# Two DMA queues for the two halves of a broadcast in a feature-interaction kernel

### What is the reference?

```python
x0 = e                                     # (1024, 39, 16), gathered from 39 tables
z0 = einsum('bid,bjd->bdij', x0, x0).reshape(B, D, 39 * 39)
cur0 = relu(einsum('bdk,kl->bld', z0, W0))             # 128 maps
next_h, direct0 = split(cur0, 2, axis=1)               # 64 + 64
z1 = einsum('bid,bjd->bdij', x0, next_h).reshape(B, D, 39 * 64)
cur1 = relu(einsum('bdk,kl->bld', z1, W1))
z = sum(concatenate([direct0, cur1], axis=1), axis=-1)
h = concatenate([z, dense_ctx], axis=1)
h = maximum(h @ W_top1 + b_top1, 0); h = maximum(h @ W_top2 + b_top2, 0); y = h @ W_top3
...
```

### What does the change do?

SyncE now issues the lower half of each group alone. ScalarE issues the upper half on its own DMA queue, at fixed places in its list: `x2 x3 x4` are the groups of this tile, `x5 x6` groups 0 and 1 of the next one. Each half has its own semaphores, and the multiply waits for both.

```diff
-ACT_ORDER = "r0 C T y r1 q0 q1 r2 q2 M r3 q3 S N H"
+ACT_ORDER = "r0 x2 C T y r1 x3 q0 q1 r2 x4 q2 M r3 x5 q3 S N H x6"
 DVE_ORDER = "m0 m1 w0 D m2 C w1 m3 w2 S m4 w3"
 SP_ORDER = "x0 x1 s x2 x3 x4"
...
-        spread = [sem(f"spread{n}") for n in range(NX)]
+        spread = [[sem(f"spread{h}_{n}") for n in range(NX)] for h in range(2)]
...
+        def spread_x(engine, t, k, h):
+
+            u = QUADS * t + k
+            if u >= NX:
+                before, quad = divmod(u - NX, QUADS)
+                if quad < SPLIT:
+                    engine.wait_ge(low_ready, split_until(before, quad) + 1)
+                else:
+                    engine.wait_ge(whole_done, before + 1)
+            else:
+                engine.wait_ge(w1_ready, 1)
+            if k == 0 or u < NX:
+                engine.wait_ge(x_stored[t % RING], 16 * (t // RING + 1))
+            src = x_dram[t % RING, h, QUAD * k:QUAD * k + QUAD, :].rearrange("n c -> (n c)")
+            engine.dma_start(xz[h * NEXT:h * NEXT + NEXT, u % NX, :],
+                             src.partition_broadcast(NEXT)).then_inc(spread[h][u % NX], 16)
...
-                for h in range(2):
-                    sp.dma_start(xz[h * NEXT:h * NEXT + NEXT, u % NX, :],
-                                 src[h].partition_broadcast(NEXT)).then_inc(spread[u % NX], 16)
...
-                        spread_x(t, k)
+                        spread_x(sp, t, k, 0)
...
-                dve.wait_ge(spread[u % NX], 32 * (u // NX + 1))
+                for h in range(2):
+                    dve.wait_ge(spread[h][u % NX], 16 * (u // NX + 1))
...
+                    if kind == "x" and inside(t + k // QUADS) and t >= -1:
+                        spread_x(act, t + k // QUADS, k % QUADS, 1)
```

### Where does the old version spend its time?

The page is one execution under the profiler, slowest core; times in us unless marked ns, Lnnn a source line. Parts: engine busy times, 40 slices in busy tenths (PEclk is TensorE's granted clock), DMA queues, the critical chain, the costliest instruction groups (busy, mean ns, idle before and its releaser), DMA issues.

```text
span 952.2 us, 8171 instructions
## 1 busy us (share of the span) xinstructions
PE 798.3 (84%) x2894; PEld 518.7 (54%) x2894; DVE 702.0 (74%) x381; ACT 494.1 (52%) x525; POOL 514.8 (54%) x316
## 2 busy tenths in 40 slices
PE   1047989979889898989889898989899898999876
PEld 1024656556556565656556565556556565556554
DVE  2003888787878779887778869787788869887884
ACT  1025565556555465556655475555555475646431
POOL 6778888888888888884588808884000000000000
PEclk9998999999999999999999999999999999999989
DMA  5036999998999999998899998998899988998990
GB/s 169 7 72 128 211 201 209 207 209 183 187 210 209 184 189 212 212 211 180 184 209 210 202 196 184 209 210 185 190 217 219 204 187 188 219 221 178 220 216 15
DMA packets 39292, 177.46 MB, mean 186 GB/s; under 512 B 11150, under 2 KB 16638, under 8 KB 18644
## 3 DMA queue, kind: packets, MB, share of 16 engines
q1 hardware_dynamic: 29268, 174.37, 86.5%
q0 software_dynamic: 9984, 2.58, 2.4%
HBM read 174.27 MB, written 2.63 MB: 186 GB/s over the span
## 4 chain that ended last, share of the span: by engine, by line
DVE 29%; DMA 27%; PE 23%; issue 11%; ACT 6%; POOL 4%; SPq 1%; DVEq 0%; ACTq 0%
DMA xz<-x_dram 26%; DVE zl L320 14%; DVE xz L312 11%; PE psum L524 7%; PE psum L536 6%; POOL rows L297 4%; PE psum L554 3%; ACT zh L401 3%; PE psum L546 2%; PE psum L565 2%; PE psum L574 2%; DVE cur_sum L337 1%; DVE direct_sum L337 1%; SPq L246 1%; PE psum L513 1%
## 5 line engine op out<-in xcount | busy, mean ns | idle before, releaser
L297 POOL DMA_INDIRECT rows<-tbl_dram,ids_all x312 | 514.6, 1649 | 139.9 <-issue 94.2
L312 DVE TENSOR_TENSOR xz<-xz,hid 128x2048 f32<-128x2048 f32 x160 | 365.0, 2288 | 90.8 <-DMA xz<-x_dram 74.2
L320 DVE TENSOR_TENSOR zl<-xz,zh 128x2048 fp32r<-128x2048 f32 x128 | 292.5, 2285 | 57.2 <-ACT zh L401 57.1
L401 ACT CAST zh<-xz 128x2048 fp32r<-128x2048 f32 x128 | 243.8, 1904 | 118.0 <-DVE xz L312 117.2
L536 PE MATMUL psum<-zh,wh 128*128 128x512 f32 x512 | 208.8, 408 | 28.7 <-ACT zh L401 28.7
L524 PE MATMUL psum<-z,w 112*128 112x512 f32 x448 | 213.4, 602 | 0.5 <-ACT z L393 0.5
L536 PE MATMUL psum<-zh,wl 128*128 128x512 f32 x512 | 204.9, 400 | 0.0
L546 PE MATMUL psum<-zl,wh 128*128 128x512 f32 x512 | 160.0, 435 | 50.8 <-DVE zl L320 50.8
L546 PEld LDWEIGHTS psum<-zl,wh 128*128 128x128 f32 x512 | 95.6, 193 | 104.7 <-DVE zl L320 70.3
L393 ACT ACTIVATE z<-psum 112x1024 f32<-112x1024 f32 (+1 forms) x128 | 114.1, 917 | 68.8 <-PE psum L513 68.8
L536 PEld LDWEIGHTS psum<-zh,wh 128*128 128x128 f32 x512 | 98.9, 193 | 56.7 <-ACT zh L401 19.6
(11 more groups left out here) (41 smaller groups left out, 269.0 us busy)
## 6 DMA issues: line engine op xcount, KB each, us to landing
xz<-x_dram SPq DMA_DIRECT2D x320, 512.0 KB, 8.8
rows<-tbl_dram,ids_all POOLq DMA_INDIRECT x312
x_dram<-xrows SPq DMA_DIRECT2D x32, 80.0 KB
xz<-w_dram SPq DMA_DIRECT2D x1, 1024.0 KB, 7.8
top<-top_dram SPq DMA_DIRECT2D x2, 512.0 KB, 9.4
w<-w0a_dram SPq DMA_DIRECT2D x1, 392.0 KB, 3.8
xz<-w0b_dram SPq DMA_DIRECT2D x1, 392.0 KB, 4.4
xz<-sel_dram SPq DMA_DIRECT2D x1, 358.3 KB
```

Source lines behind the costliest of these rows:

```text
L297: pool.indirect_dma_start(rows[:, b % 2, f * DIM:(f + 1) * DIM], None, tables[f], bass.IndirectOffsetOnAxis(ap=ids_all[:, b, f:f + 1], axis=0)
L312: dve.tensor_tensor(z, z, hid[:, t % RING:t % RING + 1, :].to_broadcast([P, QUAD, COLS]), ALU.mult).then_inc(multiplied, 1)
L320: dve.tensor_tensor(zl[:, s % NZ, :], xz[:, u % NX, :], zh[:, s % NZ, :].bitcast(F32), ALU.subtract).then_inc(low_ready, 1)
L401: act.copy(zh[:, s % NZ, :], xz[:, u % NX, :]).then_inc(rounded, 1)
```

### How fast was the old version?

| | |
|---|---|
| median of 3 runs | 955.35 us |
| profiled execution, its own time | 954.34 us |
| its span in the trace | 952.2 us |
| PE busy (matmul) | 798.3 us, 84% |
| DVE busy | 702.0 us, 74% |
| ACT busy | 494.1 us, 52% |
| POOL busy | 514.8 us, 54% |
| hardware DMA queue q1 | 174.37 MB, 86.5% of 16 engines' span |
| chain that ended last, by engine | DVE 29%, DMA 27%, PE 23%, issue 11%, ACT 6% |
| multiply (line 312) idle, waiting for `xz<-x_dram` | 74.2 us in 54 waits |

### What was expected?

The transfers were taken as the tight part, 27.0 us a tile; late upper halves made loops of 28.6 us, 33.6 with the tower. +0.8 us for 25 tiles and +4.5 for 7 gave about 52 us: 1008 us, range 965 to 1050.

### Did it help?

Run time went up by 6.9%.

The changed kernel takes 1024.05 us (median of 4 runs, 1013.49 to 1029.80) against 955.04 us (median of 4): 69 us more. The ratio, 1.0688 with a 95% interval of 1.0602 to 1.0774, leaves out the longest of the four, 1029.80 us, which counts as a slow execution and is the one that was profiled, with a span of 1027.7 us. So the differences between the two profiles, 75.5 us of span, are a little larger than those between the medians.

A forecast was written before the change was run, and what follows sets the result against it.

The forecast's parts named there:

- the loop closes: Group 1's upper half: second multiply to third subtraction's end, late issue and landing repeat every 28.6 us against 27.0 a tile.
- the 15.6: On VectorE, from a tile's second multiply to the end of its third subtraction: 535.5 - 519.95 = 15.6 us.
- the 4.4 of the best case: Landing of group 1's upper half once relieved of the queue: 4.4 us at best against 8.7.
- The sum: Over all tiles, the late issues add about 52 us, with ScalarE's time for issuing on top.
- the spread over the tiles: TensorE's backlog before the last Relu shrinks when VectorE runs later, so +0.8 us for 25 tiles, +4.5 for 7.
- The tower's loop of 33.6 us: In the tile with the tower, group 1's issue is 13.6 us late: 15.6 + 13.6 + 4.4 = 33.6 us.
- The strongest way to the other side: Two queues write x's halves together and faster, 2.88 us waits vanish, below 27.0 us a tile; about 925 us; faster 0.17.
- ScalarE's issuing time: ScalarE's time spent issuing the upper halves comes on top of the about 52 us; no size given.
- the last Relu's end: ScalarE issues group 1's upper half behind the last Relu, at 517.6 us, 8.6 us after its buffer is free.

### Why was the prediction right?

**The main cause.** ScalarE works through its list in order, and the change put two of the five upper halves of a tile behind steps that wait for something later than the buffer. The half of the next tile's group 1 stood behind the Relus of the first layer, which wait for TensorE; it was issued 6.0 to 8.6 us after its buffer was free, and 11.7 to 13.3 us in the tiles with the tower. VectorE's multiply of group 1 then waited 153.8 us in all for its x, 48.6 before the change. The half of group 2 stood behind the next tile's first rounding, which waits for that tile's first multiply, and its multiply waited 24.9 us in all, 4.7 before. With these two issued ahead of the Relus, and all else of the change kept, the kernel took 958.62 us in place of 1024.05; with the same two held back on SyncE's own queue, and no second queue at all, 1038.48 us. So it is the lateness of these issues that costs the time, and not the second queue.

**That the loop closes, and its length.** The forecast was a loop of three terms: 15.6 us from the multiply of group 1 (a tile's second) to the end of the third subtraction, then 8.6 us until ScalarE issues (13.6 with the tower), then 4.4 us to land. That made 28.6 us, 33.6 with the tower, against 27.0 us a tile. The trace has 560.19 - 532.58 = 27.6 and 593.79 - 560.19 = 33.6 us between two such multiplies. With the tower the terms are near the forecast: 15.6, 13.3 and 4.6 us. In the ordinary tile all three were off and partly cancel. The first is 546.48 - 532.58 = 13.9 us, and the 15.6 had been read in the tile with the tower. The issue goes out when the first of the three Relus starts and not when the last ends, 7.5 us late and not 8.6. And the half took 6.13 us to land, not the 4.4 of the best case.

**The sum.** About 52 us was forecast, 69 came. The step that was mis-sized is the spread over the tiles (+0.8 us for 25, +4.5 for 7). The tower runs in one tile of four; averaged over seven sets of four tiles, the tile with the tower went from 25.4 to 33.0 us, the next from 30.1 to 25.7, the third from 26.5 to 31.6, the fourth from 25.5 to 26.8. The tower's loop of 33.6 us came true, but the estimate set it against the mean of 27.0 us, while that tile had taken 25.4, and then trimmed the difference to 4.5. The next tile, in which VectorE had stood waiting for the split of x, became 4.4 us shorter and the third 5.1 us longer, where +0.8 was forecast for each. Over eight sets these two misses are about -42 and +34 us and nearly cancel, so it is partly luck that the sum came this near.

In the third tile two late halves act on one loop, and the forecast had no term for the second, that of group 2. This is the timeline of VectorE in the changed kernel at such a tile (L313 the multiply, L321 the subtraction):

```profile
495.56 2.28 DVE L321 TENSOR_TENSOR zl<-xz,zh 128x2048 fp32r<-128x2048 f32 x1
497.76 4.49 DVE L313 TENSOR_TENSOR xz<-xz,hid 128x2048 f32<-128x2048 f32 x2
...
509.72 2.29 DVE L313 TENSOR_TENSOR xz<-xz,hid 128x2048 f32<-128x2048 f32 x1 [3.77 <-DMA xz<-x_dram]
...
516.94 2.28 DVE L321 TENSOR_TENSOR zl<-xz,zh 128x2048 fp32r<-128x2048 f32 x1
...
532.58 2.29 DVE L313 TENSOR_TENSOR xz<-xz,hid 128x2048 f32<-128x2048 f32 x1 [6.76 <-DMA xz<-x_dram]
```

and of ScalarE:

```profile
500.08 1.90 ACT L402 CAST zh<-xz 128x2048 fp32r<-128x2048 f32 x1 [3.65 <-DVE xz L313]
500.09 0.45 ACTq L244 DMA_DIRECT2D xz<-x_dram  x1
...
527.58 0.45 ACTq L244 DMA_DIRECT2D xz<-x_dram  x1
```

Group 2's buffer was free when the subtraction ended at 497.84 us, its half went out at 500.09, when the first of the two multiplies was done, and the multiply that needs it started at 509.72 after a wait of 3.77 us. In the stretch before, 490 to 500 us, the DMA share had been 0.59 to 0.61; from 500 to 510 us it was 1.03 to 1.04, and the half took over 9 us to land. This wait lies inside the loop of group 1: from its multiply, the second of the two (499.97), to the third subtraction's end (519.22) it took 19.2 us, against 13.9 in the ordinary tile, and the late issue (527.58) and the landing came on top, 32.6 us in all. Without group 1's lateness the wait is mostly absorbed: with that issue alone moved ahead of the Relus, the multiply of group 2 still waited 15.6 us in the seven third tiles (22.0 in the changed kernel), but these took 27.0 us on average and the kernel 968.66 us. Moving group 2's issue as well gave 958.62.

**Two queues are not faster than one.** The strongest way to the other side was that the halves, side by side on two queues, would move faster and the waits vanish. Where the engines were full, they moved no faster: two queues 209 and 212 GB/s (the kernel with both late issues moved ahead of the Relus, DMA share 1.03 and 1.04; the windows of its third and fourth tile are below), one queue 213 and 209 GB/s (the same tiles of the kernel before, 1.04 both).

```profile
578.40:605.76 27.36, 24.01 (x88) 15.57 (x87) 22.23 (x15) 16.75 (x17) 23.20 (x14) 1.00 1.03 209
605.76:632.04 26.28, 23.40 (x83) 14.95 (x83) 20.78 (x10) 14.60 (x16) 22.82 (x12) 1.00 1.04 212
```

The Trainium skill says so on its page "DMA: Bandwidth & Descriptors", section "Issuing engines are not separate DMA queues": transfers started by different engines run on the same 16 DMA engines and interleave, and starting them from several saves only the time of the issue itself. These numbers agree.

**ScalarE's issuing time.** The forecast said that it comes on top. With all 160 issues on ScalarE but none behind the Relus the kernel is 0.53% (0.33 to 0.73) slower than before, some 5 us, and that holds everything that is left, so the issuing costs about that at most, unless something else became faster. With 96 of the issues on ScalarE, those of groups 3, 4 and 0, the kernel took 959.25 us, so what is left does not go with their number. What the 5 us are was not taken apart.

**What stays open.** Part of the 69 us passes through TensorE's clock. The changed kernel's 2894 matmuls were busy for 832.8 us in place of 798.3, at a mean granted clock of 0.942 in place of 0.980 of full speed. The mean does not order the times, for the run of 1023.19 us had 0.918, less than the profiled one of 1029.80. Two windows of the changed kernel (TensorE's busy time second, then those of the other engines; at the end its granted clock, DMA share and GB/s):

```profile
510.00:515.00 5.00, 0.21 (x2) 0.13 (x1) 5.00 (x4) 2.82 (x2) 4.39 (x3) 0.81 0.80 162
515.00:520.00 5.00, 5.00 (x12) 3.94 (x13) 5.00 (x3) 1.91 (x1) 4.39 (x3) 0.50 0.94 205
```

TensorE was busy for 0.21 us of 5 while the multiply of group 2, started at 509.72, and the steps behind it came through, and in the next 5 us it was granted 0.50, the lower level of 1.2 GHz. The lower clock came behind the wait, and in the kernel with both issues early the window of the same tile of its set (578.40 to 605.76 us) was granted 1.00. The stretch at the lower clock lies inside the loop that was 32.6 us long. How much of the 69 us it makes was not separated; the matmuls' busy time grew by 832.8 - 798.3 = 34.5 us, an upper estimate of what their slowing cost. It is not shown as a cause of its own: with both issues early TensorE's busy time is back at 797.5 us.

### What carries over to other kernels?

An issue given to a compute engine's queue goes out when that engine's list reaches it, so compare, for each issue, the moment its buffer is free with the last wait that stands ahead of it in the list; here 6 to 13 us of lateness on one of a tile's ten transfers, and 2 to 6 us on another, made the kernel 6.9% slower. Lateness costs where a multiply then waits for the transfer: the half of group 0, 6.8 us late in one tile of four, stayed on ScalarE in a kernel of 959.25 us. If the issues have to move, put each ahead of the first step that waits for something later than its buffer; one token moved by two steps was worth 55 us. And where the DMA engines already run at a share near 1, a second queue brought no bandwidth here (209 to 213 GB/s with one or two), while the gaps from late issues lost it (155 GB/s in the tile with the tower, 202 before).

### What did the runs show of the hardware that was not expected?

In these rows ScalarE issues a DMA ahead of the compute step that stands before it in its list, once that step's waits are met, and does not wait until the step has run. The timelines of VectorE and ScalarE in the changed kernel, around the fourth rounding and the issue behind it:

```profile
542.00 2.29 DVE L313 TENSOR_TENSOR xz<-xz,hid 128x2048 f32<-128x2048 f32 x1
```

```profile
543.90 1.03 ACT L394 ACTIVATE z<-psum 112x1024 f32<-112x1024 f32 x1 [2.68 <-PE psum L516]
544.38 0.45 ACTq L244 DMA_DIRECT2D xz<-x_dram  x1
544.82 1.90 ACT L402 CAST zh<-xz 128x2048 fp32r<-128x2048 f32 x1
```

The rounding (L402) waits for the multiply, which ends at 544.29 us, but ScalarE is still busy with a square. The issue that follows the rounding in the list goes out at 544.38, 0.44 us before the rounding itself starts. An unmet wait does hold it back: in the ordinary tiles the half of group 1, three Relus down the list, was issued within 0.1 us of the start of the first of them, the one that waits for TensorE (553.97 and 553.96 us). So what delayed these issues was the waits ahead of them and not the work. The forecast, which let the issue wait for the last Relu's end, put it 1.8 us too late: in the kernel before the first Relu started at 515.81 us and the last ended at 517.61.

The Trainium skill's page "Advanced Engine Details and Errata", section "Sequencer Loop", has the sequencer push an instruction for the engine into a queue, where it waits for semaphores and resources. The issue ahead of the rounding, which was still waiting for ScalarE, agrees with that.
